# A graph attention layer on one core: maximum over 16 tiles first, GpSimd for most of y, chunk ends spread out

## The chip, the cores and the metric

The kernel runs on one core of a Trainium2 chip. Its engines are TensorE (PE in the profile, its weight loads PEld), VectorE (DVE), ScalarE (ACT), GpSimd (POOL) and the sync engine (SP), which here only starts DMAs. The metric is the time of one execution on the device in microseconds (us), lower is better. Three runs of the kernel before took 254.64, 254.96 and 255.4 us.

## The reference

```python
h = x @ W                                   # x: 4096 x 128, W: 128 x 128
s1, s2 = h @ a[:128, 0], h @ a[128:, 0]     # one score of each row as target, one as neighbour
e = leaky_relu(s1[:, None] + s2[None, :], 0.2)
att = softmax(where(adj > 0, e, -1e12), axis=1)     # adj: 4096 x 4096, int32
out = layernorm(x + elu(att @ h), axis=-1)
```

## The kernel before

exp(leaky_relu(s1 + s2)) is the larger of two products. Divided by a factor of the target row it becomes max(r, q) f, with r = exp(-0.8 s1 + ...) for the target, and q = exp(0.8 s2 + ...) and f = exp(0.2 s2 + ...) for the neighbour. So p = min(max(r, q), mask), with a mask of zeros and huge numbers, and the matrix product runs over p and y = [f h, f], whose last column gives the softmax's sum. A maximum of s2 stands in the exponents to keep them in range.

The 4096 target rows are four chunks of 1024 (c), the neighbours 32 steps of 128 (k). In each step VectorE makes p (128 x 1024) into a ring of eight (`weigh`, L635; in halves or quarters `weigh_piece`, L640), ACT makes the mask of two steps at a time from a 1 MB piece of adj (`mask`, L452), and TensorE adds p^T y for eight tiles into the PSUM (`add_up`, L939), two instructions a tile. VectorE can be eight steps ahead of TensorE, ACT's masks eight steps ahead of VectorE, and adj's DMAs, started by SP, four pieces ahead of ACT. Each engine takes its instructions in the order in which they are written; semaphores join them.

Ahead of the first step stands the start. TensorE computes h and both scores tile by tile (`sum_h`, L910) and the score rows of the first chunk (`sum_rows`, L917). VectorE copies scores and finds the maximum of s2 over 24 tiles; TensorE spreads it over the partitions (L930); VectorE makes the bias (L618 to L621), ACT the first r (L427), q, f, and y of the first steps (L439). The last eight tiles of s2 come later: the whole maximum (`late_peak`, `whole_top`) gives a new bias, r, q and f, the sums made with the old ones are kept scaled (`save_early`, L500) and y of the old tiles is scaled down (`drop_y`, L507). r of all rows goes by a transpose (L973) and GpSimd's DMAs through DRAM into all partitions (L328 to L332).

After the last step of a chunk, its end is done beside the first steps of the next: VectorE's `totals` behind step TOTALS_AT = 7 (L700 to L714), h_new on GpSimd (L355), exp on ACT (L467) behind the mask EXP_AT, `residual` (L723, L726) behind step RESIDUAL_AT of the second eight, `row_moments` (L732, L736) behind MOMENTS_AT, rstd on GpSimd (L364, L368), `normalise` (L742) behind RESULT_AT. The last chunk's end is split in six groups of tiles (TAIL), the first of three.

Of the kernel before, what the change touches and what calls it, by code (L numbers as in the profile page):

```python
# [30 lines left out]
ALU = mybir.AluOpType  # L31
# [28 lines left out]
EXP_AT = 1  # L60
RESIDUAL_AT, MOMENTS_AT, RESULT_AT = 3, 4, 6
EARLY = STEPS - TILES
PEAK_AT, TOP_AT, CUT_AT, TURNED_AT, SHARE_AT, HSUM_AT = 4, 7, 9, 13, 16, 27
PE_TOP_AT, PE_TURN_AT, PE_HSUM_AT = 5, 10, 20
# [18 lines left out]
def gat_layer(nc, x_rows, x_head, x_next, x_c1, x_c2, x_c3, packed, identity, adj, out, r_dram):  # L83
    with ExitStack() as ctx:
# [85 lines left out]
        def h_sums(c):  # L170

            return acc(1 if c == 1 else 0)

        def sums_of(c, k, n):

            if c == 0 and k < EARLY:
                return acc(1)[:, n]
            return last_sums_of(range(n, n + 1))[:, 0] if c == CHUNKS - 1 else acc(c)[:, n]
# [12 lines left out]
        wa_ps = ps[:, BANK:BANK + HW]  # L191
        early_max_ps = ps[:, 7 * BANK:7 * BANK + P]
        max_ps = ps[:, 2 * BANK:2 * BANK + P]
        s1_ps = (ps[:, 5 * BANK:5 * BANK + FIRST], ps[:, 6 * BANK - FIRST:6 * BANK], ps[:, 6 * BANK:7 * BANK])
        r_turned_ps = ps[0:STEPS, 0:P]
        hsum_ps = ps[:, BANK:BANK + P]
# [41 lines left out]
        own_r_landed = sem("own_r_landed")  # L238
        r_landed = sem("r_landed")
# [57 lines left out]
        def _(sp):  # L297
            sp.dma_start(weights[:], packed).then_inc(w_landed, 16)
            for i, piece in ((1, x_next), (2, x_c1), (3, x_c2), (4, x_c3)):
                lo, hi = PIECES[i]  # L300
                sp.dma_start(xT[:, lo:hi], piece).then_inc(xT_landed[i], 16)
            sp.dma_start(ident[:], identity).then_inc(ident_landed, 16)
            for k in range(PAIR):
                sp.dma_start(adj_ring[:, 0, k], adj[0][:, k]).then_inc(first_adj[k], 16)
# [20 lines left out]
        def _(pool):  # L325

            pool.wait_ge(r_rows_ready, 1)
            pool.dma_start(r_dram, r_turned_sb[:]).then_inc(r_stored, 16)  # L328
            pool.wait_ge(r_stored, 16)
            r_line = r_dram.rearrange("t p -> (t p)").unsqueeze(0)  # L330
            pool.dma_start(r[:, 0:ROWS], r_line[:, 0:ROWS].broadcast_to([P, ROWS])).then_inc(own_r_landed, 16)
            pool.dma_start(r[:, ROWS:N], r_line[:, ROWS:N].broadcast_to([P, N - ROWS])).then_inc(r_landed, 16)  # L332
# [9 lines left out]
            for c in range(2):  # L342
                pool.dma_start(x_sb[:, c], x_rows[c]).then_inc(x_landed[c], 16)
# [26 lines left out]
            for c in range(CHUNKS - 1):  # L370
                new_h(c, c, range(TILES))
                pool.wait_ge(part_ready, c + 1)
# [25 lines left out]
        def _(act):  # L398
# [14 lines left out]

            def copy_h(c):
                act.wait_ge(h_summed, c + 1)
                act.wait_ge(scores_copied, c + 1)
                nc.scalar.copy(y3[:, c * TILES:(c + 1) * TILES, 0:P], h_sums(c)[:, :, 0:P]).then_inc(h_copied[c], 1)

            sum_of_x(0)
            sum_of_x(1)  # L420
            copy_h(1)
            copy_h(2)

            def first_rows(piece):
# [7 lines left out]
            act.wait_ge(scores_copied, CHUNKS - 1)  # L432
# [46 lines left out]
            copy_h(3)  # L479
# [11 lines left out]
            def save_early():  # L491
# [42 lines left out]
            def behind_turn_2(s):
                if s == 0:
                    sum_of_x(3)
                else:
                    first_y(4 + s)

            def behind_turn_3(s):  # L540
                if s == BODY - 1:
                    save_early()

            def behind_chunk_0(s):
                if s < EARLY // TILES:
                    drop_y(s)
# [4 lines left out]
            for c in range(1, CHUNKS):  # L551
                turn_of_masks(c * TURNS, between=behind_chunk_0 if c == 1 else None)
# [31 lines left out]
        def _(dve):  # L584
# [11 lines left out]
            def copy_scores(c):  # L596
                dve.wait_ge(h_summed, c + 1)
                nc.vector.tensor_copy(scores[:, c * TILES:(c + 1) * TILES, :], h_sums(c)[:, :, P:HW]).then_inc(scores_copied, 1)

            def copy_h(c):  # L600
                nc.vector.tensor_copy(y3[:, c * TILES:(c + 1) * TILES, 0:P], h_sums(c)[:, :, 0:P]).then_inc(h_copied[c], 1)
# [3 lines left out]
            copy_scores(1)  # L605
            dve.wait_ge(scores_copied, 2)
            nc.vector.reduce_max(part_max[:, 0:1], s2[:, 0:2 * TILES], AX.X).then_inc(part_max_done, 1)
# [3 lines left out]
            dve.wait_ge(h_summed, 3)  # L611
            nc.vector.reduce_max(part_max[:, 1:2], h_sums(2)[:, :, P], AX.X).then_inc(part_max_done, 1)
# [3 lines left out]
            copy_scores(2)  # L616
# [27 lines left out]
            for piece, cols in enumerate(R_PIECES):  # L644
# [5 lines left out]
                if piece == 1:  # L650
                    copy_scores(CHUNKS - 1)
# [14 lines left out]
            def late_peak():  # L666

                dve.wait_ge(scores_copied, CHUNKS)
# [77 lines left out]
            for k in range(HALVED, STEPS):  # L746
# [4 lines left out]
                if k == EARLY:  # L751
                    dve.wait_ge(qf_ready, 1)
                    dve.wait_ge(own_r_landed, 16)
                if k < EARLY:
                    weigh(early_r[:], k, early_q[:, k:k + 1])
                else:
                    weigh(r[:, 0:ROWS], k, q[:, k:k + 1])
                if k == PEAK_AT:
# [3 lines left out]
                if k == CUT_AT:  # L762
                    dve.wait_ge(r_cols_raw, 1)
                    nc.vector.tensor_scalar(r_cols[:], r_cols[:], CUT, None, ALU.min).then_inc(r_cols_cut, 1)
                if k == TURNED_AT:
# [8 lines left out]
            for c in range(1, CHUNKS):  # L774
                rows = r[:, c * ROWS:(c + 1) * ROWS]
                if c == 1:
                    dve.wait_ge(r_landed, 16)
# [10 lines left out]
                def turn_of_steps(turn, between):  # L788
                    for k in range(PAIR * BODY):
# [3 lines left out]
                        weigh(rows, k, q[:, bass.ds(turn * (PAIR * BODY) + k, 1)])  # L793
# [3 lines left out]
                def last_stages(k):  # L797
                    if k == RESIDUAL_AT:
                        residual(c - 1, c - 1, range(TILES))
                    if k == MOMENTS_AT:  # L800
# [84 lines left out]
        def _(pe):  # L885
# [11 lines left out]
            def sum_h(c):  # L897

                if c == 0:
                    pe.wait_ge(xT_landed[0], 16)  # L900
                else:
                    pe.wait_ge(xT_landed[c + 1], 16)
                if c >= 2:
                    pe.wait_ge(h_copied[0 if c == 2 else 2], 1)
                    pe.wait_ge(scores_copied, 1 if c == 2 else 3)
                for n in range(TILES):
# [128 lines left out]
```

## Time and profile before

| | before |
|---|---|
| median of three runs | 254.96 us |
| profiled execution, its own time | 254.56 us |
| its span, first to last instruction | 252.8 us |
| PE busy | 243.7 us (96%) |
| DVE busy | 210.1 us (83%) |
| ACT busy | 154.2 us (61%) |
| POOL busy | 39.5 us (16%) |
| read from HBM | 73.60 MB, mean 300 GB/s |

An instruction's row names its line in the kernel, its output and inputs, and its shape. Matmuls are pipelined: a row's time is shorter than its count times the mean of one. "Idle before" is the time for which the engine had nothing to do ahead of the row, with what ended it. Of the reads, 67.1 MB are adj, which is read once; the rest are x, r and instructions.

### The profile page before, as it was taken

The page shows a single profiled execution, that of the slowest core. Times are in us where ns is not written, and L with a number is a line of the kernel's source. Part 1 is how long each engine was busy: PE and PEld are TensorE (multiplying, and loading weights), DVE is VectorE, ACT ScalarE, POOL GpSimd, SP SyncE. Part 2 cuts the span into 40 slices and gives each one's busy share as a digit, 9 for nine tenths or more (in the row PEclk, how much of TensorE's full clock was granted, in tenths as well). Part 3 has the DMA queues.
Part 4 walks back from the last instruction along what each step waited for, and adds up shares of the span by engine and source line. Part 5 has one row for each costly group of instructions (what it writes and reads, how often), then busy time and mean ns, then how long its engine had stood idle before and what let it go on. Part 6 is the DMA issues. An engine that isn't in the chain of part 4 may idle for free.

```text
span 252.8 us, 5568 instructions
## 1 busy us (share of the span) xinstructions
PE 243.7 (96%) x2146; PEld 240.9 (95%) x2146; DVE 210.1 (83%) x341; ACT 154.2 (61%) x155; POOL 39.5 (16%) x47
## 2 busy tenths in 40 slices
PE   8899999999999999899999999999999999999991
PEld 6799999999999998899999999999999999999991
DVE  1499989885689597999869998997679997998874
ACT  4399999937994194677830963775630863750352
POOL 0000011600001805000003142000003133000252
PEclk9999999999999999999999999999999999999997
DMA  6999999999999559999993299999982299600011
GB/s 185 412 412 354 430 351 388 375 427 419 426 420 384 214 169 424 373 430 428 417 421 162 83 399 422 333 388 424 390 283 105 66 379 410 231 3 0 0 54 34
DMA packets 12580, 75.99 MB, mean 301 GB/s; under 512 B 1408, under 2 KB 2448, under 8 KB 4368
## 3 DMA queue, kind: packets, MB, share of 16 engines
q1 hardware_dynamic: 11088, 69.67, 69.9%
q0 software_dynamic: 1328, 5.78, 6.0%
q8 instruction: 13, 0.21, 0.3%
q10 hardware_dynamic: 144, 0.26, 0.3%
q14 instruction: 7, 0.06, 0.1%
HBM read 73.60 MB, written 2.11 MB: 300 GB/s over the span
## 4 chain that ended last, share of the span: by engine, by line
PE 58%; ACT 12%; DVE 9%; DMA 7%; issue 7%; POOL 5%; SPq 0%; DVEq 0%; POOLq 0%; ACTq 0%
PE ps L939 56%; ACT mask_ring L452 6%; DMA adj_ring<-adj 5%; POOL h_new L355 3%; DMA xT<-x_c 2%; ACT y L439 2%; PE ps L910 2%; DVE p_ring L635 2%; POOL rstd L368 1%; ACT x_copy L411 1%; ACT early_sums L500 1%; DVE resid L857 1%; POOL rstd L388 1%; DVE num L714 1%; ACT y L507 1%
## 5 line engine op out<-in xcount | busy, mean ns | idle before, releaser
L939 PE MATMUL ps<-y,p_ring 128*128 128x129 f32 (+1 forms) x1984 | 223.7, 275 | 1.7 <-DVE p_ring L635 1.5
L939 PEld LDWEIGHTS ps<-y,p_ring 128*128 128x128 f32 x1984 | 222.5, 192 | 2.2 <-issue 2.0
L452 ACT ACTIVATE mask_ring<-adj_ring 128x2048 bf16<-128x2048 int32 x62 | 117.1, 1905 | 40.3 <-DVE p_ring L635 28.6
L635 DVE SCALAR_TENSOR_TENSOR p_ring<-r,q,mask_ring 128x1024 f32<-128x1024 f32 x100 | 126.0, 1311 | 15.6 <-PE ps L939 8.3
L355 POOL TENSOR_TENSOR h_new<-num,scale 128x1024 f32<-128x1024 f32 x3 | 12.0, 4000 | 105.5 <-issue 73.0
L635 DVE SCALAR_TENSOR_TENSOR p_ring<-early_r,early_q,mask_ring 128x1024 f32<-128x1024 f32 x20 | 24.8, 1278 | 1.5 <-ACT mask_ring L452 1.3
L467 ACT ACTIVATE exp_h<-h_new 128x1024 f32<-128x1024 f32 x3 | 3.2, 1058 | 29.4 <-POOL h_new L355 29.4
L742 DVE TENSOR_SCALAR res<-resid,moments,rstd 128x128 f32<-128x128 f32 x25 | 6.8, 341 | 5.4 <-POOL rstd L368 4.7
L439 ACT ACTIVATE y<-y 128x128 f32<-128x128 f32 x32 | 10.2, 390 | 0.0
L564 ACT ACTIVATE open_h<-ps 128x128 f32<-128x128 f32 (+1 forms) x6 | 1.9, 309 | 13.2 <-DVE floored L835 13.2
L910 PEld LDWEIGHTS ps<-weights,xT 128*128 128x128 f32 x64 | 7.4, 191 | 1.5 <-DMA xT<-x_c 1.0
L910 PE MATMUL ps<-weights,xT 128*128 128x130 f32 x64 | 7.9, 279 | 0.9 <-DMA xT<-x_c 0.8
L939 PE MATMUL ps<-y,xT 128*128 128x129 f32 x64 | 8.1, 275 | 0.0
L368 POOL TENSOR_TENSOR rstd<-var_eps,power 128x8 f32<-128x8 f32 x3 | 7.6, 2549 | 0.3
L939 PEld LDWEIGHTS ps<-y,xT 128*128 128x128 f32 x64 | 7.6, 192 | 0.0
L411 ACT ACTIVATE x_copy<-xT 128x1024 f32<-128x1024 f32 x4 | 4.2, 1052 | 3.9 <-DMA xT<-x_c 2.0
L328 POOL DMA_DIRECT2D r_dram<-r_turned_sb x1 | 0.8, 761 | 36.2 <-DVE r_turned_sb L767 36.2
L364 POOL TENSOR_SCALAR var_eps<-moments 128x8 f32<-128x8 f32 x3 | 3.5, 1153 | 17.2 <-DVE moments L736 17.2
L723 DVE SCALAR_TENSOR_TENSOR part_sum<-exp_h,x_sb 128x1024 f32<-128x1024 f32 x3 | 3.7, 1217 | 2.9 <-ACT exp_h L467 2.9
L640 DVE SCALAR_TENSOR_TENSOR p_ring<-early_r,early_q,mask_ring 128x512 f32<-128x512 f32 (+1 forms) x9 | 5.9, 691 | 0.2
L578 ACT ACTIVATE res<-resid,shift,rstd 128x128 f32<-128x128 f32 x7 | 3.2, 489 | 3.7 <-POOL shift L392 3.7
L383 POOL TENSOR_SCALAR var_eps<-moments 128x1 f32<-128x1 f32 (+1 forms) x5 | 1.2, 231 | 27.7 <-DVE moments L869 27.5
(102 smaller groups left out, 95.3 us busy)
## 6 DMA issues: line engine op xcount, KB each, us to landing
adj_ring<-adj SPq DMA_DIRECT2D x63, 1024.0 KB, 7.7
x_sb<-x_rows POOLq DMA_DIRECT2D x4, 512.0 KB, 11.5
xT<-x_c SPq DMA_DIRECT2D x3, 512.0 KB, 6.8
r<-r_dram POOLq DMA_DIRECT2D x1, 1536.0 KB, 13.6
out<-res POOLq DMA_DIRECT2D x3, 512.0 KB, 7.5
adj_ring<-adj SPq DMA_DIRECT2D x2, 512.0 KB, 8.5
r<-r_dram POOLq DMA_DIRECT2D x1, 512.0 KB, 8.0
out<-res SPq DMA_DIRECT2D x5, 64.0 KB, 1.6
```

Of the source, the lines that this page charges most:

```text
L355: nc.gpsimd.tensor_tensor(rows_of(h_new, tiles).rearrange("p (n c) -> p n c", c=P), rows_of(num, tiles).rearrange("p (n c) -> p n c", c=P) ...
L364: nc.gpsimd.tensor_scalar(var_eps[:, t], moments[:, t, 1], EPS, None, ALU.add).then_inc(var_ready, 1)
L368: nc.gpsimd.tensor_tensor(rstd[:, t], var_eps[:, t], power[:, t], ALU.pow).then_inc(rstd_ready, 1)
L411: nc.scalar.activation(x_copy[:], xT[:, c * ROWS:(c + 1) * ROWS], ACT.Identity, accum_out=x_part[:, c:c + 1]).then_inc(xsum_done, 1)
L439: return nc.scalar.activation(y3[:, t, 0:P], y3[:, t, 0:P], ACT.Copy, scale=y3[:, t, P:P + 1])
L452: nc.scalar.activation(mask_ring[:, s], adj_ring[:, s], ACT.Relu, scale=OPEN).then_inc(mask_ready, 1)
L635: nc.vector.scalar_tensor_tensor(p_tile, rows, q_col, m, ALU.max, ALU.min).then_inc(p_ready, 1)
L640: return nc.vector.scalar_tensor_tensor(p_ring[:, k, cols], early_r[:, cols], early_q[:, k:k + 1], m, ALU.max, ALU.min)
L723: nc.vector.scalar_tensor_tensor(part_sum[:, cols], exp_h[:, cols], 1.0, x_sb[:, c % 2, cols], ALU.min, ALU.add).then_inc(part_ready, 1)
L742: u = nc.vector.tensor_scalar(res[:, c % 2, cols], resid[:, cols], moments[:, n, 0:1], rstd[:, n:n + 1], ALU.subtract, ALU.mult)
L910: m = nc.tensor.matmul(h_sums(c)[:, n, 0:HW], xT[:, t * P:(t + 1) * P], w_ext, start=True, stop=True)
L939: m = nc.tensor.matmul(sums_of(c, k, n)[:, 0:YW], p_of(c, k)[:, n * P:(n + 1) * P], y_tile, start=(first and slot == 0), stop=True, skip_g ...
```

## The change

The first maximum is taken over 16 tiles instead of 24 (EARLY), so 16 steps use the first bias. TensorE sums the first chunk's score rows right behind its h; ACT copies them to r in SBUF and makes the first r from there, later the whole r of these rows from the same copy, in place of a DMA. h of the last two chunks lies three tiles to a bank; the last tile of h comes behind step 6. GpSimd scales y of steps 12 to 31 (`spread_y`) and does the scaling down; r is loaded chunk by chunk. At a chunk's end exp, residual, moments and result come 2 masks and 4 to 5 steps later, and VectorE's loop over steps is written out. Excerpts:

```diff
-EXP_AT = 1
-RESIDUAL_AT, MOMENTS_AT, RESULT_AT = 3, 4, 6
-EARLY = STEPS - TILES
+EXP_AT = 3
+RESIDUAL_AT, MOMENTS_AT, RESULT_AT = 7, 0, 3
+EARLY = 2 * TILES
...
-            for i, piece in ((1, x_next), (2, x_c1), (3, x_c2), (4, x_c3)):
+            for i, piece in ((1, x_next), (2, x_c1)):
...
             sp.dma_start(ident[:], identity).then_inc(ident_landed, 16)
+            for i, piece in ((3, x_c2), (4, x_c3)):
...
+            def spread_y(group):
...
+                if group * Y_GROUP >= EARLY:
+                    pool.wait_ge(qf_ready, 2)
+                    pool.wait_ge(h_copied[group * Y_GROUP // TILES], 1)
+                else:
+                    pool.wait_ge(early_qf_ready, 2)
+                    pool.wait_ge(h_copied[1], 1)
+                    pool.wait_ge(y_scaled, 1)
...
+                nc.gpsimd.tensor_tensor(y3[:, t, 0:P], y3[:, t, 0:P], f[:, t].unsqueeze(2).broadcast_to([P, Y_GROUP, P]), ALU.mult
+                                        ).then_inc(y_spread, 1)
...
+            pool.wait_ge(drop_ready, 1)
+            pool.wait_ge(p_used, EARLY)
+            for group in range(EARLY // TILES):
...
             for c in range(CHUNKS - 1):
                 new_h(c, c, range(TILES))
+                if c + 2 < CHUNKS:
+                    load_r(c + 2)
...
+            def keep_rows(b):
+
+                act.wait_ge(s1_summed, b + 1)
+                nc.scalar.copy(r[:, b * BANK:(b + 1) * BANK], s1_ps[b]).then_inc(rows_kept, 1)
...
+            def late_rows():
...
+                nc.scalar.activation(r[:, 0:ROWS], r[:, 0:ROWS], ACT.Exp, bias=q_bias[:], scale=-(1.0 - ALPHA)).then_inc(late_r_raw, 1)
...
             def late_peak():
 
-                dve.wait_ge(scores_copied, CHUNKS)
+                copy_scores(3)
+                dve.wait_ge(last_h_summed, 1)
...
-                turn_of_steps(1, last_stages)
-                with dve.Fori(2, TURNS - 1 if c == CHUNKS - 1 else TURNS) as turn:
-                    turn_of_steps(turn, None)
+                turn_of_steps(1, join_x)
+                turn_of_steps(2, last_stages)
+                if c < CHUNKS - 1:
+                    turn_of_steps(TURNS - 1, None)
...
-                if k >= Y_GROUP and k % Y_GROUP == 0:
+                if k in (Y_GROUP, 2 * Y_GROUP):
                     pe.wait_ge(y_scaled, k // Y_GROUP)
+                elif k > 2 * Y_GROUP and k % Y_GROUP == 0:
+                    pe.wait_ge(y_spread, k // Y_GROUP - 2)
...
+                if k == PE_LAST_H_AT:
+                    pe.wait_ge(h_copied[2], 1)
+                    h_tile(LAST_H).then_inc(last_h_summed, 1)
```

TensorE's order at the start. `weights,xT` is h with both scores, `xT,wa_wide` the score rows, `peak,ones_sq` the maximum, `y,p_ring` the steps, eight products each. Before, from the first h on:

```order
L910 MATMUL ps<-weights,xT 128x130 x24
L917 MATMUL ps<-xT,wa_wide 128x256 x2
L930 MATMUL ps<-peak,ones_sq 128x128
L917 MATMUL ps<-xT,wa_wide 128x256 x2
L910 MATMUL ps<-weights,xT 128x130 x8
L939 MATMUL ps<-y,p_ring 128x129 x48
L969 MATMUL ps<-peak,ones_sq 128x128
L939 MATMUL ps<-y,p_ring 128x129 x40
```

After, the same stretch:

```order
L989 MATMUL ps<-weights,xT 128x130 x8
L1000 MATMUL ps<-xT,wa_wide 128x512 x2
L989 MATMUL ps<-weights,xT 128x130 x12
L1016 MATMUL ps<-peak,ones_sq 128x128
L989 MATMUL ps<-weights,xT 128x130 x11
L1032 MATMUL ps<-y,p_ring 128x129 x56
L989 MATMUL ps<-weights,xT 128x130
L1032 MATMUL ps<-y,p_ring 128x129 x16
L1067 MATMUL ps<-peak,ones_sq 128x128
```

The score rows stand behind eight tiles of h instead of 24 and in one piece, the first maximum inside the third chunk's h, and one tile of h behind seven steps.

VectorE's order at the end of the first chunk, from the first weighing behind the totals on. `part_sum` and `resid` are the residual, `stats` and `moments` the moments, `res` the result. Before:

```order
L635 SCALAR_TENSOR_TENSOR p_ring<-r,q,mask_ring 128x1024 x4
L723 SCALAR_TENSOR_TENSOR part_sum<-exp_h,x_sb 128x1024
L726 SCALAR_TENSOR_TENSOR resid<-h_new,part_sum 128x1024
L635 SCALAR_TENSOR_TENSOR p_ring<-r,q,mask_ring 128x1024
L732 BN_STATS stats<-resid 128x6 x8
L736 BN_AGGR moments<-stats 128x2 x8
L635 SCALAR_TENSOR_TENSOR p_ring<-r,q,mask_ring 128x1024 x2
L742 TENSOR_SCALAR res<-resid,moments,rstd 128x128 x8
L635 SCALAR_TENSOR_TENSOR p_ring<-r,q,mask_ring 128x1024
```

After:

```order
L716 SCALAR_TENSOR_TENSOR p_ring<-r,q,mask_ring 128x1024 x8
L805 SCALAR_TENSOR_TENSOR part_sum<-exp_h,x_sb 128x1024
L808 SCALAR_TENSOR_TENSOR resid<-h_new,part_sum 128x1024
L716 SCALAR_TENSOR_TENSOR p_ring<-r,q,mask_ring 128x1024
L814 BN_STATS stats<-resid 128x6 x8
L818 BN_AGGR moments<-stats 128x2 x8
L716 SCALAR_TENSOR_TENSOR p_ring<-r,q,mask_ring 128x1024 x3
L824 TENSOR_SCALAR res<-resid,moments,rstd 128x128 x8
L716 SCALAR_TENSOR_TENSOR p_ring<-r,q,mask_ring 128x1024 x20
```

Eight weighings stand ahead of the residual instead of four, and three instead of two between moments and result.

GpSimd's order up to the end of the first chunk (`y<-y` with 4x128 is `spread_y`, `y<-y,drop` the scaling down). Before:

```order
L328 DMA r_dram<-r_turned_sb 32x128
L331 DMA r<-r_dram 128x1024
L332 DMA r<-r_dram 128x3072
L335 ISA
L335 TENSOR_TENSOR x_pair<-x_part 128x2
L337 TENSOR_TENSOR x_sum<-x_pair 128x1
L340 TENSOR_SCALAR x_sum_wide<-ones_sq,x_sum 128x128
L343 DMA x_sb<-x_rows 128x1024 x2
L355 TENSOR_TENSOR h_new<-num,scale 128x1024
```

After:

```order
L370 TENSOR_TENSOR y<-y 128x4x128 x2
L383 DMA r_dram<-r_turned_sb 32x128
L370 TENSOR_TENSOR y<-y 128x4x128
L378 DMA r<-r_dram 128x1024
L370 TENSOR_TENSOR y<-y 128x4x128 x2
L391 TENSOR_TENSOR x_pair<-x_part 128x2
L393 TENSOR_TENSOR x_sum<-x_pair 128x1
L396 TENSOR_SCALAR x_sum_wide<-ones_sq,x_sum 128x128
L402 TENSOR_SCALAR y<-y,drop 128x8x129 x2
L403 DMA x_sb<-x_rows 128x1024
L415 TENSOR_TENSOR h_new<-num,scale 128x1024
```

Five groups of y and two scalings down stand around the store and the load of r, ahead of the load of x's rows and of h_new; the own rows' load and the one of three chunks are gone from here.

## Rows read from the trace of the kernel before

**Rows 1.** Windows: stretch, length, busy us per engine (instructions), clock, DMA share, GB/s.
```profile
0.00:15.37 15.37, 13.44 (x93) 11.43 (x94) 5.69 (x21) 7.74 (x14) 0.19 (x4) 1.00 0.89 322
102.20:225.50 123.30, 123.30 (x1105) 123.30 (x1106) 111.61 (x149) 71.94 (x40) 14.87 (x9) 1.00 0.79 311
```

**Rows 2.** Waits of PE: line <- releaser: us in total, times, longest.
```profile
PE ps L939 <- DVE p_ring L635: 1.5, 1, 1.5
...
PE ps L910 <- DMA xT<-x_c: 0.8, 1, 0.8
```

**Rows 3.** Chain that ended last: start, length, what.
```profile
102.10 131.59 PE ps L939 x1176
```

**Rows 4.** Timeline of PE: start, us, engine, line, out<-in, count, [idle before].
```profile
4.83 2.05 PE L910 MATMUL ps<-weights,xT 128*128 128x130 f32 x16
...
7.72 3.84 PE L910 MATMUL ps<-weights,xT 128*128 128x130 f32 x32 [0.84 <-DMA xT<-x_c]
...
11.40 1.03 PE L917 MATMUL ps<-xT,wa_wide 128*128 128x256 f32 x4
...
12.37 0.46 PE L930 MATMUL ps<-peak,ones_sq 128*128 128x128 f32 x2
...
15.37 1.06 PE L939 MATMUL ps<-y,p_ring 128*128 128x129 f32 x8
...
16.59 7.63 PE L939 MATMUL ps<-y,p_ring 128*128 128x129 f32 x65 [0.16 <-DVE p_ring L640]
```

**Rows 5.** Timeline, DVE and ACT, the same stretch.
```profile
9.82 0.17 DVE L598 COPY scores<-ps 128x16 f32<-128x16 f32 x1 [1.59 <-PE ps L910]
...
10.08 1.01 ACT L417 COPY y<-ps 128x1024 f32<-128x1024 f32 x1 [1.22 <-DVE scores L598]
...
11.60 0.17 DVE L612 TENSOR_REDUCE part_max<-ps 128x1 f32<-128x8 f32 x1 [0.81 <-PE ps L910]
...
11.87 0.35 DVE L615 SCALAR_TENSOR_TENSOR peak<-ident,part_max,peak 128x128 f32<-128x128 f32 x1
...
12.87 0.29 DVE L618 TENSOR_REDUCE early_top<-ps 128x1 f32<-128x128 f32 x1 [0.56 <-PE ps L930]
...
13.38 0.47 ACT L427 ACTIVATE early_r<-ps,early_q_bias 128x256 f32<-128x256 f32 x1
...
15.69 2.08 DVE L640 SCALAR_TENSOR_TENSOR p_ring<-early_r,early_q,mask_ring 128x512 f32<-128x512 f32 x3
```

**Rows 6.** Timeline, end of the first chunk: DVE, POOL, ACT, PE.
```profile
81.02 4.86 DVE L635 SCALAR_TENSOR_TENSOR p_ring<-r,q,mask_ring 128x1024 f32<-128x1024 f32 x4
...
81.25 6.39 POOL L355 TENSOR_TENSOR h_new<-num,scale 128x1024 f32<-128x1024 f32 x1 [32.47 <-DVE num L714]
...
87.68 1.06 ACT L467 ACTIVATE exp_h<-h_new 128x1024 f32<-128x1024 f32 x1 [8.58 <-POOL h_new L355]
...
94.77 1.19 POOL L364 TENSOR_SCALAR var_eps<-moments 128x8 f32<-128x8 f32 x1 [3.88 <-DVE moments L736]
...
98.63 2.14 DVE L742 TENSOR_SCALAR res<-resid,moments,rstd 128x128 f32<-128x128 f32 x8 [1.58 <-POOL rstd L368]
...
102.10 2.16 PE L939 MATMUL ps<-y,p_ring 128*128 x17 [1.50 <-DVE p_ring L635]
```

**Rows 7.** Timeline, end of the third chunk: DVE, POOL.
```profile
193.56 6.51 DVE L635 SCALAR_TENSOR_TENSOR p_ring<-r,q,mask_ring 128x1024 f32<-128x1024 f32 x4
...
193.79 2.81 POOL L355 TENSOR_TENSOR h_new<-num,scale 128x1024 f32<-128x1024 f32 x1 [38.07 <-issue]
...
211.88 15.63 DVE L635 SCALAR_TENSOR_TENSOR p_ring<-r,q,mask_ring 128x1024 f32<-128x1024 f32 x13
```

**Rows 8.** Timeline: a small GpSimd operation while VectorE weighs.
```profile
46.16 1.53 POOL L340 TENSOR_SCALAR x_sum_wide<-ones_sq,x_sum 128x128 f32<-128x128 f32 x1
```

**Rows 9.** Page part 6, issues from GpSimd: KB each, us to landing.
```profile
r<-r_dram POOLq DMA_DIRECT2D x1, 512.0 KB, 8.0
```

**Rows 10.** Page part 5, y on ACT: busy, mean ns, idle before.
```profile
L439 ACT ACTIVATE y<-y 128x128 f32<-128x128 f32 x32 | 10.2, 390 | 0.0
```

More of the change, by code:

```diff
@@ L237, in gat_layer @@
         r_stored = sem("r_stored")
-        own_r_landed = sem("own_r_landed")
-        r_landed = sem("r_landed")
+        rows_kept = sem("rows_kept")
+        late_r_raw = sem("late_r_raw")
+        late_r_ready = sem("late_r_ready")
+        last_h_summed = sem("last_h_summed")
+        last_h_copied = sem("last_h_copied")
+        y_spread = sem("y_spread")
+        r_landed = [sem(f"r_landed{c}") for c in range(1, CHUNKS)]
         r_raw = sem("r_raw")
@@ L340, in _ @@
             nc.gpsimd.tensor_scalar(x_sum_wide[:], ones_sq[:], x_sum[:], None, ALU.mult).then_inc(xsum_spread, 1)
-            for c in range(2):
-                pool.dma_start(x_sb[:, c], x_rows[c]).then_inc(x_landed[c], 16)
+            pool.wait_ge(drop_ready, 1)
+            pool.wait_ge(p_used, EARLY)
+            for group in range(EARLY // TILES):
+                t = slice(group * TILES, (group + 1) * TILES)
+                nc.gpsimd.tensor_scalar(y3[:, t, 0:YW], y3[:, t, 0:YW], drop[:], None, ALU.mult).then_inc(y_dropped, 1)
+            pool.dma_start(x_sb[:, 0], x_rows[0]).then_inc(x_landed[0], 16)
             def rows_of(tensor, tiles):
@@ L551, in _ @@
             for c in range(1, CHUNKS):
[L552 removed]
+                turn_of_masks(c * TURNS)
                 turn_of_masks(c * TURNS + 1, c - 1)
@@ L896, in _ @@
             pe.wait_ge(wa_set, 1)
[L897 to L906, printed above, removed]
-                    t = c * TILES + n
-                    if t * P == HALF:
-                        pe.wait_ge(xT_landed[1], 16)
-                    m = nc.tensor.matmul(h_sums(c)[:, n, 0:HW], xT[:, t * P:(t + 1) * P], w_ext, start=True, stop=True)
-                m.then_inc(h_summed, 1)
@@ L913, in sum_rows, with h_tile @@
[L913 to L923 removed]
+            def h_tile(t):
+                return nc.tensor.matmul(h_home(t), xT[:, t * P:(t + 1) * P], w_ext, start=True, stop=True)
@@ new lines, in _ @@
+            pe.wait_ge(xT_landed[0], 16)
+            for t in range(TILES):
+                if t * P == HALF:
+                    pe.wait_ge(xT_landed[1], 16)
+                m = h_tile(t)
+            m.then_inc(h_summed, 1)
+            pe.wait_ge(wa1_spread, 1)
+            for b in range(2):
+                nc.tensor.matmul(s1_ps[b], wa1_wide[:], xT[:, b * BANK:(b + 1) * BANK], start=True, stop=True).then_inc(s1_summed, 1)
+            pe.wait_ge(h_copied[0], 1)
+            pe.wait_ge(scores_copied, 1)
@@ new lines, in _ @@
+            pe.wait_ge(xT_landed[2], 16)
+            for t in range(TILES, 2 * TILES):
+                m = h_tile(t)
+            m.then_inc(h_summed, 1)
+            pe.wait_ge(rows_kept, 2)
+            pe.wait_ge(xT_landed[3], 16)
+            for t in range(2 * TILES, 3 * TILES):
+                m = h_tile(t)
+                if t == 2 * TILES + EARLY_MAX_AT:
+                    pe.wait_ge(consts_set, 1)
+                    pe.wait_ge(peak_set, 2)
+                    nc.tensor.matmul(early_max_ps, ones_sq[:], peak[:], start=True, stop=True).then_inc(early_max_spread, 1)
@@ L934, in add_up @@
+            for t in range(3 * TILES, LAST_H):
+                m = h_tile(t)
+            m.then_inc(h_summed, 1)
             def add_up(c, k, tiles, y_tile, first):
                 for n in tiles:
-                    slot = LAST_HOME[n][1] if c == CHUNKS - 1 else n % 2
+                    slot = LAST_HOME[n][1] if c == CHUNKS - 1 else n % 3 if c == 0 and k < EARLY else n % 2
                     m = nc.tensor.matmul(sums_of(c, k, n)[:, 0:YW], p_of(c, k)[:, n * P:(n + 1) * P], y_tile,
```

192 lines of the change are left out of this document (114 added, 78 removed).

## The prediction

> **What bounds the kernel now.** I read the windows first, then the waits of PE, the chain, the timeline of the start, and last the timeline at the ends of chunks. The windows show TensorE busy for all of 123.30 us between 102.20 and 225.50, at a granted clock of 1.00, its 2.4 GHz level, while VectorE is busy 111.61 and ScalarE 71.94 of them [rows 1]. The chain has 1176 records in 131.59 us, 0.112 us each [rows 3]. A step (one 128-row block of neighbours against eight tiles, two records a tile) is 16 records, 1.79 us, and 128 steps are 229 us of a span of 252.8. So the change can be worth something in three places only: before the first step, where TensorE waits between steps, and behind the last p.
>
> The waits of PE name 1.5 us for VectorE's p, once, and 0.8 us for x [rows 2]. At the start, h of two chunks begins at 7.72 behind the 0.84 us wait for x, then come s1 rows (four records, 1.03 us, twice), the maximum at 12.37 and the last chunk of h; the first step starts at 15.37, stops, and goes on at 16.59 with 0.16 us of waiting for p [rows 4]. Beside that runs a chain that is as long: h, maximum, top, bias, ACT's exponential, VectorE's p [rows 5]. At the end of the first chunk VectorE weighs four steps (81.02 to 85.88), then sits until GpSimd's h_new (81.25 to 87.64) and ACT's exp are there, adds x, weighs one, takes moments, weighs two, waits 1.58 us for rstd, and scales; step 15 of the second chunk comes late and TensorE idles 1.50 us [rows 6]. In the third chunk the same work costs TensorE nothing [rows 7].
>
> The sum is made against the profiled execution: 254.56 us, 1.8 us more than its span, and 0.40 below the median of the three runs shown (254.96).
>
> **Chunk ends spread out.** TensorE entered the second chunk 15 steps before 100.60 (102.10 less the wait), so at 100.60 - 15 x 1.79 = 73.75. After the change VectorE weighs eight steps behind the totals instead of four: 4.86 / 4 = 1.22 us each, 81.0 + 9.7 = 90.7. Residual, one weighing and moments took from the end of exp (88.74) to GpSimd's first operation on the moments (94.77), 6.0 us [rows 6]: 96.7. Three weighings go to 100.4, GpSimd's 3.9 us (94.77 to 98.63) to 100.6, the scaling's 2.1 to 102.7 [rows 6], and step 20's p is there at 104.0. TensorE wants it at 73.75 + 20 x 1.79 = 109.6. Slack 5.6 us where before 1.5 were missing. If h_new gets through only when VectorE stops at 90.7, 1.8 us more (it ended 87.64, VectorE had stopped at 85.88 [rows 6]) and the exp's 1.06 still leave 2.8. So the wait goes: 1.5 us gained; at worst 0.
>
> The third chunk and the tail pay with cover. There steps 16 to 28 of the fourth chunk are weighed back to back, 15.63 / 13 = 1.20 us each from 211.88 [rows 7], to 227.5, and four more end at 232.3. TensorE's last group starts with step 20, at 102.10 + 69 x 1.79 = 225.6, and takes three tiles of each of 12 steps, 6 x 0.112 = 0.67 us a step, so it wants the last p at 225.6 + 11 x 0.67 = 233.0: slack 0.7. The change leaves VectorE the same operations, holds it about 0.6 us behind a full ring (eight steps ahead at most) and saves most of the 1.6 us wait for rstd, since three weighings now stand between. I take 0; if that saving fails, TensorE waits up to 0.5.
>
> **The start.** TensorE now sums the first chunk's score rows (two 512-wide products) behind the first chunk of h, into the 0.84 us in which it waited for x [rows 4]. Four records of 512 cost what eight of 256 did: 2 x 1.03 less the overlap, 1.75 us. So 6.75 + 1.75 = 8.5, then h of the second chunk. Before, VectorE read that h 2.10 us after its start (7.72 to 9.82 [rows 4, 5]): now 10.6. It was the third chunk that had to be read, at 11.60; from there to the maximum's product were 0.77 us (12.37). One copy of scores now stands between, 0.1: 10.6 + 0.77 + 0.1 = 11.47, that is 0.9 earlier. TensorE has put half of the third chunk's h there (8.5 + 12 x 2 x 0.12 = 11.4) and hardly waits. The rest follows at its old distance: top (12.87), bias, ACT (13.38) [rows 5], each 0.9 earlier, provided ACT has done two copies of rows, a sum of x and a copy of h by 12.5: a copy of this size took 1.01 [rows 5], so 3.1 to 3.4 us from 8.0 and two short waits, near 12.0. VectorE's first p rows also lose a copy of scores (0.12). TensorE meanwhile does the other half of the chunk and seven tiles of the last: 11.5 + 0.25 + 0.96 + 1.68 = 14.4 against 15.37. Both arms come out about 1.0 earlier; the eighth tile moves behind step 6 and gives 0.24 of that back, and VectorE's 2.08 us for three half steps [rows 5] still paces the second half of step 0. I take 0.85 us gained, ends 0.4 (if ACT or the mask's data pace it) and 1.2.
>
> Behind it one point comes close. With 0.4 us of halts in step 0, TensorE ends step 6 at 14.4 + 0.4 + 7 x 1.79 = 27.3 and step 8, with the tile of h between, at 31.1. VectorE waits behind step 10's p for the maximum that follows: 0.5 to its top (12.37 to 12.87), 0.5 to the bias (13.38) [rows 4, 5], 32.1, and step 11's p at 33.4. TensorE needs it at 31.3 + 2 x 1.79 = 34.9. Slack 1.5; costed at nothing, and 0 to 1 if ACT's masks, which I can't place as closely, come late.
>
> **y on GpSimd.** Five of eight groups of y, 20 of 32 tiles at 0.39 us [rows 10], leave ACT: 7.8 us it need not do, and three drops. ACT isn't on the path, so nothing is gained directly. GpSimd's new form isn't in the trace. Nearest is h_new, the same multiplication by a broadcast column at twice the size: 2.81 us in the third chunk and 6.39 in the first [rows 6, 7], so 1.4 to 3.2 for one group (below that nothing in the trace speaks). VectorE pays too: its four weighings there took 6.51 us instead of 4.86 [rows 6, 7], 1.65 lost, 0.8 for half the size. The first group starts when ACT has scaled y of steps 4 to 7, near 21, and hits step 5's p, which has next to no slack at the start: a stall of 0 to 0.5, I take 0.15. The others lie where VectorE is 1.6 us or more ahead and gaining 0.57 us a step (1.79 - 1.22). In queue order behind them stand the store of r, its load (8.0 us for one chunk [rows 9], issued near 46 and wanted near 60), the sum of x (a 128-wide operation took 1.53 [rows 8]) wanted by TensorE after step 24 near 34.9 + 14 x 1.79 = 60, and two drops wanted near 72.7: 1.5 to 6.4 each from the nearest rows [rows 6, 8], begun near 54. All fit unless GpSimd is held up for long.
>
> The Trainium skill has a rule on this pair: SBUF — State Buffer, section Who interferes with whom, says a VectorE operation with two inputs in SBUF and a GpSimd operation that reads SBUF exclude each other, and the one that starts first holds the port to its end. The third chunk agrees (1.65 us lost by VectorE), the first doesn't: GpSimd there outwaited all four weighings. By the rule each group would wait for one weighing at most and the sum would stay as below; by the first chunk's row it is the slower rival.
>
> **r.** Own rows of r are now kept in SBUF from the scores and made anew by ACT (1.05) and VectorE (two cuts of 0.43): VectorE pays 0.86 us once, inside its lead. One 512 KB load is dropped and the others spread over chunks, wanted 15 us or more after issue; 0.
>
> **Sum.** 254.56 - 1.50 - 0.85 + 0.15 = 252.36. The profiled execution was 0.40 below the median, the new one may lie anywhere among its runs; I add 0.25 and predict 252.6.
>
> **Rivals.**
> 1. The front gives nothing: the first p is paced by ACT or by the mask's data rather than by the maximum, or step 5 is hit by GpSimd in full. For it: VectorE is busy without a gap there. Against: every link of the chain starts from h of an earlier chunk. 254.56 - 1.50 + 0.25 = 253.3.
> 2. The wait at the chunk's end only moves, since residual now comes four steps later and GpSimd has more to do. For it: the first chunk's 6.39 us. Against: 2.8 us of slack even then. 254.56 - 0.85 + 0.25 = 254.0.
> 3. Slower: GpSimd can't get in while VectorE weighs back to back. The group for steps 16 to 19 can start only when q and f are there, near 33; VectorE from then on weighs without a gap until its ring is full. TensorE reaches step 16 near 34.9 + 5 x 1.79 = 43.9 and waits; VectorE, three steps ahead, fills up to step 23, from 41 on 7 x 1.2 + 0.9 = 50.3, GpSimd then needs 0.9, 51.2: 7.3 us. It decides from the point where that group is held over 10 us. For it: the first chunk's h_new, held over four weighings. Against: chunks two and three, where it got in behind one. 252.6 + 7.3 = 259.9.
>
> **Chances.** Forecast 0.63, first rival 0.18, second 0.10, third 0.09. A difference under 0.3% (0.76 us, so from 254.2 to 255.7) is what a measurement of this kernel can't tell from none. Faster has the first two cases and most of the third: 0.86; no change gets 0.06; slower the third rival less a tenth, 0.08. The range takes in the two smaller rivals and, below, a start gained in full with no stall (254.56 - 1.50 - 1.2 = 251.9, less 0.6, a good half of the spread of the runs of before, 254.64 to 255.4): 251.3 to 254.5.
>
> **What would show it.** Right: the wait of PE for p gone around 100; first step's product near 14.4 and step 4 about 1 us earlier; GpSimd's y groups 1.4 to 3.2 us each; an unbroken PE from about 16 to 223 but for 0.2. Wrong: a PE wait naming y from POOL, a wait at steps 4 to 11, or a new one in the last group; the start at 15 or later would fail the second term, a hole near 100 the first.

## The result, and the profile after

The changed kernel takes 252.31 us (median of 4 runs, 252.21 to 252.63); the kernel before took 254.8 us beside it (4 runs, 254.22 to 255.4). The ratio is 0.9886, 95% interval 0.9837 to 0.9935: faster by 1.1%. Forecast were 252.6 us and a range of 251.3 to 254.5. The profiled execution took 252.63 us with a span of 250.8, against 254.56 and 252.8.

Windows of the kernel after, cut as [rows 1]: from the start to the first step, and 123.30 us from step 15 of the second chunk on (length, busy us of each engine with its instructions, clock, DMA share, GB/s).

```profile
0.00:14.59 14.59, 13.53 (x88) 11.25 (x89) 5.14 (x19) 7.58 (x15) 0.19 (x4) 1.00 0.89 322
100.25:223.55 123.30, 123.30 (x1107) 123.30 (x1106) 109.96 (x152) 69.10 (x38) 16.01 (x11) 1.00 0.80 308
```

The waits of PE in the kernel after, all there are (those of before are [rows 2]):

```profile
PE ps L979 <- DVE warm L660: 1.1, 1, 1.1
PE ps L1032 <- DVE p_ring L721: 0.3, 1, 0.3
```

The 1.5 us for p and the 0.8 us for x are gone; what is left is a 1.1 us wait ahead of h, which kernels with the old start have too, and the halt inside step 0. In the chain of waits after (start, us, what) the steps run unbroken from 61.11 to 231.75, across the place where [rows 3] begins:

```profile
61.11 170.64 PE ps L1032 x1528
```

Counted by TensorE's records (16 a step), step 4 starts at 22.61 (before 23.05), step 10 at 33.81 (33.99), step 15 of the second chunk at 100.25 (102.10), the last sixteen records at 243.40 (245.34). So of 1.94 us, 0.44 are gained up to step 4, 0.26 lost by step 10, 1.67 gained up to the second chunk's step 15, and 0.09 after it. The rows behind the first two of these follow.

Timeline of the start in the kernel after (start, us, engine, line, what, [idle before]): PE, then ACT, then DVE, the rows that answer to [rows 4, 5].

```profile
5.12 2.40 PE L989 MATMUL ps<-weights,xT 128*128 128x130 f32 x16
7.36 1.88 PE L1000 MATMUL ps<-xT,wa_wide 128*128 128x512 f32 x4
9.08 2.84 PE L989 MATMUL ps<-weights,xT 128*128 128x130 f32 x24
11.83 0.46 PE L1016 MATMUL ps<-peak,ones_sq 128*128 128x128 f32 x2
...
14.59 1.30 PE L1032 MATMUL ps<-y,p_ring 128*128 128x129 f32 x8
...
12.85 0.51 ACT L504 ACTIVATE early_r<-r,early_q_bias 128x256 f32<-128x256 f32 x1 [0.43 <-DVE early_q_bias L701]
...
14.11 1.10 ACT L504 ACTIVATE early_r<-r,early_q_bias 128x256 f32<-128x256 f32 x2
...
14.63 2.69 DVE L721 SCALAR_TENSOR_TENSOR p_ring<-early_r,early_q,mask_ring 128x256 f32<-128x256 f32 x4
```

The maximum's product is 0.54 earlier, the first step 0.78. But ACT has r's second half only at 15.21, VectorE makes p of it after that, and step 0's second half starts at 16.14, 0.45 earlier than the 16.59 of [rows 4].

Timeline at the end of the first chunk in the kernel after: DVE, POOL, ACT (before: [rows 6]).

```profile
78.61 7.26 DVE L716 SCALAR_TENSOR_TENSOR p_ring<-r,q,mask_ring 128x1024 f32<-128x1024 f32 x6
86.23 3.67 DVE L716 SCALAR_TENSOR_TENSOR p_ring<-r,q,mask_ring 128x1024 f32<-128x1024 f32 x2 [0.37 <-PE ps L1032]
89.82 1.21 DVE L805 SCALAR_TENSOR_TENSOR part_sum<-exp_h,x_sb 128x1024 f32<-128x1024 f32 x1
...
99.67 2.14 DVE L824 TENSOR_SCALAR res<-resid,moments,rstd 128x128 f32<-128x128 f32 x8 [0.39 <-POOL rstd L428]
...
78.85 8.78 POOL L415 TENSOR_TENSOR h_new<-num,scale 128x1024 f32<-128x1024 f32 x1 [17.14 <-DVE num L796]
...
87.66 1.06 ACT L542 ACTIVATE exp_h<-h_new 128x1024 f32<-128x1024 f32 x1 [9.84 <-POOL h_new L415]
```

Two things differ from [rows 6]. VectorE no longer sits idle ahead of the residual, and waits 0.39 for rstd instead of 1.58. And it comes to this place 2.41 us earlier (78.61 against 81.02), which no term of the sum had. I call slack the time from the end of a p to the start of its step on TensorE. At step 15 of the second chunk it is 10.36 us, at step 20 (the forecast's 5.6) 6.18.

At the third chunk (before: [rows 7]) GpSimd takes 2.81 us again; VectorE's last weighings follow without a gap:

```profile
191.85 2.81 POOL L415 TENSOR_TENSOR h_new<-num,scale 128x1024 f32<-128x1024 f32 x1 [32.60 <-issue]
...
215.40 9.65 DVE L716 SCALAR_TENSOR_TENSOR p_ring<-r,q,mask_ring 128x1024 f32<-128x1024 f32 x8
224.97 4.86 DVE L716 SCALAR_TENSOR_TENSOR xT<-r,q,mask_ring 128x1024 f32<-128x1024 f32 x4
```

The last p is there at 229.83; worked out as in the forecast (last group from step 20 on, 223.53 + 11 x 0.67) it is wanted at 230.9.

GpSimd's new work in the kernel after:

```profile
21.13 2.07 POOL L370 TENSOR_TENSOR y<-y 128x512 f32<-128x512 f32 x1 [20.68 <-ACT y L516]
33.57 1.30 POOL L370 TENSOR_TENSOR y<-y 128x512 f32<-128x512 f32 x1 [10.37 <-ACT y L564]
...
41.53 3.42 POOL L370 TENSOR_TENSOR y<-y 128x512 f32<-128x512 f32 x1
...
54.24 6.91 POOL L402 TENSOR_SCALAR y<-y,drop 128x1032 f32<-128x1032 f32 x2
```

### The profile page after: what moved, and what is told of

The parts are those of the page before. It is cut to its first block, busy times and chain, and to the rows that moved or that the text cites. A ratio compares the mean times of both kernels' runs of the same rounds, so it can differ in the third digit from the quotient of the medians.

```text
span 250.8 us, 5487 instructions
## 1 busy us (share of the span) xinstructions
PE 244.0 (97%) x2142; PEld 241.0 (96%) x2142; DVE 218.1 (87%) x345; ACT 148.8 (59%) x138; POOL 60.2 (24%) x55
## 4 chain that ended last, share of the span: by engine, by line
PE 90%; DVE 3%; ACT 2%; POOL 2%; issue 2%; POOLq 0%; DVEq 0%
PE ps L1032 86%; PE ps L989 2%; PE ps L979 1%; POOL rstd L452 1%; PE ps L1000 1%; DVE resid L947 1%; ACT exp_h L644 1%; DVE stats L955 1%; DVE part_sum L941 0%; ACT early_r L504 0%; ACT res L653 0%; POOL minus_mean L448 0%; DVE p_ring L721 0%; DVE moments L959 0%; POOL var_eps L447 0%
## 5 line engine op out<-in xcount | busy, mean ns | idle before, releaser
L716 DVE SCALAR_TENSOR_TENSOR p_ring<-r,q,mask_ring 128x1024 f32<-128x1024 f32 x108 | 141.3, 1356 | 12.7 <-PE ps L1032 12.6
L415 POOL TENSOR_TENSOR h_new<-num,scale 128x1024 f32<-128x1024 f32 x3 | 14.4, 4796 | 81.7 <-issue 64.5
L370 POOL TENSOR_TENSOR y<-y 128x512 f32<-128x512 f32 x5 | 8.8, 1779 | 31.1 <-ACT y L516 20.7
L716 DVE SCALAR_TENSOR_TENSOR p_ring<-early_r,early_q,mask_ring 128x1024 f32<-128x1024 f32 x12 | 16.3, 1395 | 0.0
L402 POOL TENSOR_SCALAR y<-y,drop 128x1032 f32<-128x1032 f32 x2 | 6.9, 3464 | 0.0
L814 DVE BATCH_NORM_STATS2 stats<-resid 128x6 f32<-128x128 f32 x24 | 4.9, 277 | 0.0
```

The costliest lines, as they stand in the source:

```text
L370: nc.gpsimd.tensor_tensor(y3[:, t, 0:P], y3[:, t, 0:P], f[:, t].unsqueeze(2).broadcast_to([P, Y_GROUP, P]), ALU.mult).then_inc(y_spread, 1)
L402: nc.gpsimd.tensor_scalar(y3[:, t, 0:YW], y3[:, t, 0:YW], drop[:], None, ALU.mult).then_inc(y_dropped, 1)
L415: nc.gpsimd.tensor_tensor(rows_of(h_new, tiles).rearrange("p (n c) -> p n c", c=P), rows_of(num, tiles).rearrange("p (n c) -> p n c", c=P) ...
L716: nc.vector.scalar_tensor_tensor(p_tile, rows, q_col, m, ALU.max, ALU.min).then_inc(p_ready, 1)
L814: u = nc.vector.bn_stats(stats[:, n], resid[:, n * P:(n + 1) * P])
```

## The experiments

Each was timed in five rounds beside the kernel before: 254.41 us (e1 to e4), 254.5 (e5 to e8) and 254.8 (e9, e10).

**e1: the changed kernel again, unchanged.** How much of the start is the run's?

> The changed kernel once more, as the yardstick for the runs beside it and as a second profile of its start. Expected 252.3 us (2.3 to 2.6 below before). Theory: the start of the first profile was held by what landed late, TensorE's first h at 5.12 instead of 4.83; here step 4 should begin 0.2 to 0.4 us earlier than the 22.61 seen, and the step behind the late tile of h should still be 0.24 later than that. Rival: the start is paced by VectorE and ACT whatever lands, step 4 again at 22.6.

252.32 us, ratio 0.991 (0.9876 to 0.9943). PE's start in this run:

```profile
5.06 2.05 PE L989 MATMUL ps<-weights,xT 128*128 128x130 f32 x16
6.95 1.88 PE L1000 MATMUL ps<-xT,wa_wide 128*128 128x512 f32 x4
8.67 2.84 PE L989 MATMUL ps<-weights,xT 128*128 128x130 f32 x24
11.42 0.46 PE L1016 MATMUL ps<-peak,ones_sq 128*128 128x128 f32 x2
```

The first h takes 2.05 instead of 2.40 us, because the granted clock rose to 1.00 (2.4 GHz) at 4.46 and not at 5.87. The expectation put the late start down to what landed late, but the first h itself starts only 0.06 us earlier here. Everything behind follows the clock: maximum at 11.42, step 4 at 22.20. So 0.4 us at the start belong to the run, and terms of that size can't be read from one pair of profiles.

**e2: the changed kernel with the chunk ends back.**

```diff
-EXP_AT = 3
-RESIDUAL_AT, MOMENTS_AT, RESULT_AT = 7, 0, 3
+EXP_AT = 1
+RESIDUAL_AT, MOMENTS_AT, RESULT_AT = 3, 4, 6
```

with all three stages in the second eight steps.

> The changed kernel with the ends of chunks where they were before (exp behind the second mask, residual behind step 11, moments behind 12, result behind 14). Theory A: the wait of 1.5 us near 100 went for two reasons, each enough: the ends are spread, and VectorE leaves the first chunk's totals at 78.6 instead of 81.0, since ACT and the masks are ahead. Then four weighings to 83.5, h_new 1.8 later, exp, residual 88.8, weighing and moments 92.3, rstd 96.2, scaling 98.3, step 47's p at 99.6 against TensorE's 100.25: no wait, the time of the changed kernel, 252.3 within 0.3. Theory B: the spreading alone removed it; the wait returns with 1.2 to 1.7 us, 253.5 to 254.0.

252.86 us, ratio 0.9925 (0.9899 to 0.9951), still without the wait, as theory A has it, but 0.26 us above its range. End of the first chunk, POOL and DVE:

```profile
79.15 6.38 POOL L415 TENSOR_TENSOR h_new<-num,scale 128x1024 f32<-128x1024 f32 x1 [17.28 <-DVE num L796]
...
86.66 1.23 DVE L805 SCALAR_TENSOR_TENSOR part_sum<-exp_h,x_sb 128x1024 f32<-128x1024 f32 x1 [2.88 <-ACT exp_h L542]
```

It is the end of [rows 6] again, with VectorE's 2.88 us of idling, only 2.1 us earlier; slack at step 15 is 0.73. Something else in the change also removes the wait.

**e3: the kernel before with the chunk ends spread out, nothing else.** The same numbers set the other way, in the old kernel, and the loop over steps written out.

> The kernel before with nothing changed but the ends of chunks, spread as in the change (and VectorE's loop over steps written out, which that needs). Theory A and B both: the wait near 100 goes, 1.5 to 1.7 us less than before, 253.1 to 253.3. Rival: without the freed ACT, VectorE is too late for that and the wait only moves: within 0.4 of before.

252.18 us, ratio 0.9899 (0.9856 to 0.9942): all of the gain, and 0.9 us less than either theory gave. The wait of PE for p that is left, the halt in step 0:

```profile
PE ps L943 <- DVE p_ring L640: 0.2, 1, 0.2
```

DVE and POOL at the end of the first chunk:

```profile
81.44 9.65 DVE L635 SCALAR_TENSOR_TENSOR p_ring<-r,q,mask_ring 128x1024 f32<-128x1024 f32 x8
...
81.68 11.17 POOL L355 TENSOR_TENSOR h_new<-num,scale 128x1024 f32<-128x1024 f32 x1 [34.56 <-DVE num L714]
```

Here VectorE comes as late as before (81.44), and h_new is held through all eight weighings. Slack is 8.86 at step 15 and 1.71 at step 20, its least: the case that the forecast priced at 2.8. It is enough. And nothing is left for the start to explain: this kernel's step 10 starts at 33.51 with the old start, earlier than the changed kernel's 33.81.

**e4: e2 with y and its scaling down on ScalarE again.** Is VectorE early in e2 because ScalarE, relieved of y, makes masks sooner?

```diff
-            spread_y(3)
-            spread_y(4)
...
+                first_y(4 + s)
...
+                turn_of_masks(c * TURNS, between=behind_chunk_0 if c == 1 else None)
```

> The changed kernel with the ends of chunks as before and with all of y scaled, and scaled down, by ACT, so that only the start and r are changed. Theory A: VectorE is late at the totals again (80 to 81) and the wait returns with 0.8 to 1.7 us: 253.1 to 254.0, the start's gain left. Rival C: not ACT's relief but the start or the smaller load of r put VectorE ahead; no wait, 252.3.

252.47 us, ratio 0.9911 (0.9881 to 0.9942). VectorE leaves the totals at 78.70, slack 0.73, no wait. ScalarE's relief isn't it; that theory of mine fell.

**e5: the kernel before, GpSimd's loads spread.** r of the last two chunks and x's rows of the second are issued behind h_new, as in the changed kernel; nothing else.

```diff
-            pool.dma_start(r[:, ROWS:N], r_line[:, ROWS:N].broadcast_to([P, N - ROWS])).then_inc(r_landed, 16)
+            load_r(1)
...
-            for c in range(2):
-                pool.dma_start(x_sb[:, c], x_rows[c]).then_inc(x_landed[c], 16)
+            pool.dma_start(x_sb[:, 0], x_rows[0]).then_inc(x_landed[0], 16)
...
                 new_h(c, c, range(TILES))
+                if c + 2 < CHUNKS:
+                    load_r(c + 2)
+                if c == 0:
+                    pool.dma_start(x_sb[:, 1], x_rows[1]).then_inc(x_landed[1], 16)
```

> The kernel before with nothing changed but GpSimd's loads: r of the third and fourth chunk and x's rows of the second are issued behind h_new, as in the change, so 1.5 MB less go ahead of adj's pieces near 45 to 57. In the profile before, ACT's masks waited 3.8 and 1.9 us for adj there, and VectorE left the totals at 81.0; with the start and r changed but chunk ends and y as before it left them near 78.7 and the wait near 100 was away with 0.73 us to spare. Theory D: the loads ahead of adj made VectorE late; here it leaves the totals 1 to 2.4 us earlier and the wait of 1.5 shrinks to 0 to 0.5: 1.0 to 1.7 below before. Rival: ACT's three drops and 24 early steps made it late; the wait stays at 1.2 or more, within 0.4 of before.

252.08 us, ratio 0.9907 (0.9882 to 0.9933): all of the gain again, by another way, 2.4 us where at most 1.7 were expected. ScalarE's masks and VectorE's first operation of the totals, in the kernel before:

```profile
56.23 1.91 ACT L452 ACTIVATE mask_ring<-adj_ring 128x2048 bf16<-128x2048 int32 x1 [3.81 <-DMA adj_ring<-adj]
59.99 1.91 ACT L452 ACTIVATE mask_ring<-adj_ring 128x2048 bf16<-128x2048 int32 x1 [1.85 <-DMA adj_ring<-adj]
...
77.30 1.23 DVE L700 TENSOR_TENSOR early_sums<-early_sums,ps 128x1032 f32<-128x1032 f32 x1
```

and in e5:

```profile
54.48 1.91 ACT L461 ACTIVATE mask_ring<-adj_ring 128x2048 bf16<-128x2048 int32 x1 [2.19 <-DMA adj_ring<-adj]
57.53 1.91 ACT L461 ACTIVATE mask_ring<-adj_ring 128x2048 bf16<-128x2048 int32 x1 [1.13 <-DMA adj_ring<-adj]
...
74.91 1.22 DVE L709 TENSOR_TENSOR early_sums<-early_sums,ps 128x1032 f32<-128x1032 f32 x1
```

Before, 1.5 MB of r (the last three chunks) and 1 MB of x are issued between 43 and 49, while adj's pieces are under way; the first chunk's 512 KB of r goes ahead of them in both kernels. ScalarE waits 3.81 and 1.85 us for adj, VectorE for its masks, and VectorE comes 2.4 us later to the totals than in e5. With 512 KB of each there, ScalarE waits 2.34 us less in these two places, and the totals start 2.39 earlier: a wait of 1.5 becomes a slack of 0.74.

**e6: e4 with the loads of r and x back too.** What is left of the change are the start, the sixteen early steps, the rows of r kept in SBUF and VectorE's loop written out.

> The changed kernel with chunk ends, y on ACT and also GpSimd's loads as before (three chunks of r in one load, x's rows of two chunks behind it); only the start, the 16 early steps and the own rows of r are changed. Theory D: adj comes late, masks wait 3 us or more near 50 to 60, VectorE leaves the totals 1 us or more later than the 78.7 of the run with spread loads, and with 0.73 us to spare there the wait returns with 0.3 to 1.5: 252.8 to 254.0. Rival: the 16 early steps or the freed ACT gave the lead; totals near 78.7, no wait, 252.4.

254.85 us (253.24 to 256.62), ratio 1.0027 (1.0001 to 1.0052): no gain, and 0.85 us above the expected range. In the profiled execution, its fastest, PE waits for p again. ScalarE waits for adj, which between 44 and 66 us it doesn't in e4, and VectorE begins the weighings behind the totals 0.93 us later than in e4 (78.70):

```profile
PE ps L1040 <- DVE p_ring L719: 0.8, 1, 0.8
...
60.98 1.91 ACT L516 ACTIVATE mask_ring<-adj_ring 128x2048 bf16<-128x2048 int32 x1 [2.19 <-DMA adj_ring<-adj]
...
79.63 4.86 DVE L719 SCALAR_TENSOR_TENSOR p_ring<-r,q,mask_ring 128x1024 f32<-128x1024 f32 x4
```

Its step 10 starts at 33.25, the earliest of all profiles, and this one execution took 1.32 us less than the profiled one before; the median shows nothing of it. Since the loop is written out here too, writing it out isn't what removes the wait in e3.

**e7: the changed kernel, score rows behind h's second chunk.** Summed eight tiles later, and ScalarE's copies of them with it.

> The changed kernel with the score rows of the first chunk summed behind h's second chunk instead of its first. Theory S: they fill time in which TensorE must wait anyway, for x or for VectorE's copy of the first chunk's h out of the same banks (1.2 us); without them h's second chunk starts hardly earlier, the rows then hold the third chunk back until ACT has copied them, and the first maximum comes 1.8 to 2.2 us later, as does every step: 254.1 to 254.5. Rival: the start has slack ahead of VectorE's p, at most 0.3 later.

254.75 us, ratio 1.0012 (0.9991 to 1.0033), 0.25 us above theory S's range. Two waits appear, and step 4 starts at 25.09, 2.48 later than in the changed kernel:

```profile
PE ps L989 <- DVE y L683: 1.4, 1, 1.4
...
PE ps L989 <- ACT r L481: 0.7, 1, 0.7
```

So the place behind the first chunk's h matters in this layout, where the second chunk's h goes into banks out of which VectorE must have copied the first: the rows fill the 1.4 us that TensorE otherwise waits for this copy. It is a loss avoided, not a gain over the old start.

**e8: the changed kernel without three of VectorE's cuts of r,** two of the first r and one of the whole r of these rows. The mask is opened to the cut itself, so that the minimum does both; this relies on adj being 0 or 1.

> The changed kernel without VectorE's three cuts of r (two of 0.43 us inside the first steps, one of 0.68 later): ACT's masks hold the cut value itself, 2^88, so that the minimum with the mask cuts as before, for an adj of zeros and ones. Theory T: behind step 0 TensorE's own work paces the start, since between 16.14 and step 4 it idles 0.2 us only; 0.1 to 0.3 us gained, no clear difference. Rival V: VectorE paces it, so its 1.0 us less moves step 4 by 0.7 to 1.0: 251.4 to 251.6.

252.5 us, ratio 0.992 (0.9893 to 0.9946). Slack at step 4 is 1.11 and step 4 starts at 22.57 (22.61 in the changed kernel): 0.86 us less for VectorE at the start buys nothing. Behind step 0 it is TensorE that paces the start.

**e9: the kernel before with both remedies,** e3's and e5's edits together.

> The kernel before with both of the parts that each removed the wait alone: chunk ends spread out, and GpSimd's loads of r's last two chunks and of the second chunk's x rows issued behind h_new. Theory A (the gain is the removed wait and nothing else, so the second remedy adds slack and no time): the same as with either part alone, 251.8 to 252.6 us, within 0.3% of the changed kernel, no PE wait for p, and a slack of p at step 47 of 8.5 to 11 us as in the changed kernel (10.36). Rival (the two parts add, since the r and x loads ahead of adj cost something of their own): 250.5 to 251.5.

252.08 us (251.75 to 252.66), ratio 0.9877 (0.9837 to 0.9917). Slack is 10.84 at step 15 and at step 20, the least there, 3.70. The two don't add: with the wait gone, TensorE has nothing more to save in the middle.

**e10: the changed kernel, y and its scaling down on ScalarE.**

> The changed kernel with y and its scaling down on ScalarE again, all else unchanged. Theory (GpSimd's y neither costs nor gains anything, as it is off the path on either engine): 251.9 to 252.7 us, within 0.3% of the changed kernel, no PE wait for p or y. Rival 1 (GpSimd's y costs VectorE the port, and so TensorE time): 251 to 251.7. Rival 2 (ScalarE then makes masks late): a PE wait of 0.5 us or more for p somewhere in steps 4 to 31, 253 or more.

252.61 us (251.9 to 252.84), ratio 0.9892 (0.9852 to 0.9932), no wait for p or y. Step 5 has 0.76 us of slack instead of 0.12. GpSimd's y takes slack where there was some, and no time.

## Why the prediction was right, point by point

**Chunk ends: right, and the cause shown.** The wait went, and with it 1.67 us between two profiles (forecast 1.50). Step 20's p came at 103.01 (forecast 104.0) and its slack was 6.18 (5.6). That these agree so well is partly luck: the forecast has VectorE at 81.0 behind the totals, and it came at 78.61. In e3, without that lead, the slack is 1.71, below even the 2.8 of the forecast's worse case. It is still enough, so e3 shows that this part alone does it. What the forecast missed is that the change holds a second remedy, which it costed at nothing: "One 512 KB load is dropped and the others spread over chunks, wanted 15 us or more after issue; 0". e5 shows it worth the same alone, e6 that without both the wait is back, e9 that both together are worth no more than one. The wait needed only 1.5 us, and either part supplies it.

**The start: the term that was mis-sized, 0.85 forecast, about 0 measured.** The step that failed is the use of "the 0.84 us in which it waited for x". Of the four profiles with the old start (before, e3, e5, e9) only that of before has this wait. There the granted clock rose early, at 4.15 us, and by the trace the second chunk of x landed late, at 7.68; in e3, e5 and e9 the clock rose at 5.16, 6.58 and 5.11, x landed between 6.83 and 6.89, and TensorE never waited for it. The new start gains where the clock rises early: step 4 starts at 22.20 in e1 (rise at 4.46) and at 22.08 in e6 (4.03), against 23.05 in before, and x landed at 7.41 and 7.39 there, when TensorE was already at the score rows. It gains nothing where the clock rises late: 22.94 in e2 (6.56) against 22.92 in e5 (6.58), and at step 10 it is 0.28 behind (34.15, 33.87).

Four profiles have the old start (before, e3, e5, e9) and six the new one without e8's edit (after, e1, e2, e4, e6, e10). Their means are 22.77 and 22.54 for step 4, 33.71 and 33.73 for step 10. So on the mean 0.23 is gained, and the late tile of h, two records in 0.22 us behind step 6, gives it back. The medians show no gain either: the three kernels with the old start and no wait for p in the middle take 252.08 to 252.18 us, the six with the new start and no such wait (e7 left out) 252.31 to 252.86. How often the clock rises early in executions without a profile isn't known. Within the start, the maximum was forecast at 11.47 (11.83, and 11.42 in e1) and the first step at 14.4 (14.59, 14.18); beyond it, step 0's second half waits for ScalarE's r, which the forecast named only as the lower end's reason.

**Why the total held all the same.** Two errors offset each other here, which is luck: the start gave next to nothing, and by the medians the wait's end gave more than forecast. The medians of the nine kernels without the wait (e7 left out) lie 1.6 to 2.7 us below before's, 2.2 on the mean. That is more than the 1.67 that the pair of profiles shows for the wait, and makes up for most of the missing 0.85. The two kernels that keep the wait scatter most, 253.28 to 256.9 for before and 253.24 to 256.62 for e6; each of the others stays within 1.4 us. A wait whose length follows the landing of adj would do that, and the profiled executions (wait 0.8 in 253.24 us, 1.5 in 254.56) point that way, but none of the long executions was profiled: argued, not shown.

**y on GpSimd: 0.15 forecast, 0 measured.** The first group did hit step 5's p, 1.92 us instead of 1.28, and left 0.12 of slack. One group took 1.0 (two in 2.06) to 3.4 us (forecast 1.4 to 3.2), the two scalings down 6.91 together. e10 shows no time in it.

**The tail and r's cuts: right.** The last p had about 1.1 us (forecast 0.7), and e8 shows that the cuts lie in slack.

**The rivals.** The first (front gives nothing) was right about the front and wrong about the total, 253.3. The second fell: no wait moved. The third, GpSimd held out by back-to-back weighings, did not happen to y, but it did to h_new: 8.78 us in after, 11.17 in e3, over six and eight weighings, where [rows 6] have 6.39 over four. It stayed harmless only since slack there was 8.55 and 4.09 at the next step behind the residual.

## What to carry to other kernels

Where one engine is busy to the end, a short wait late in the program is the sum of lateness collected on the way to it, and any of several edits that return as much removes it whole: look for the earliest place where the late engine loses time (here ScalarE waiting for adj, whose DMAs share the time with loads not wanted for 60 us or more), and don't add up the remedies. A gap at the start that rests on a landing or on the clock's rise is to be seen in a second execution before it is priced, and two starts are to be compared at a like rise of the clock. Before a change of many parts is believed, run each part alone: here a few lines (e3 or e5) gave what the whole change gave.

## What the runs showed of the hardware

- GpSimd's multiplication over 128 x 1024 ended 1.76 us behind the end of VectorE's unbroken weighings in before (85.88, 87.64), after (85.87, 87.63) and e3 (91.09, 92.85), after four, six and eight of them; at the third chunk it got in behind one and took 2.81. The Trainium skill (SBUF — State Buffer, section Who interferes with whom) says that the one that starts first holds the port to its end; these rows show that the one outside may also miss the boundaries between instructions. When it gets in and when it misses stays open.
- TensorE's granted clock rose from 1.2 to 2.4 GHz at different times in nearly equal starts: between 4.03 us (e6) and 6.58 (e5) in the twelve profiles, though TensorE ran its warm-up products from 1.06 on in all of them. The first eight tiles of h took 2.05 us with the rise at 4.46 (e1), 2.40 at 5.87 (after) and 2.74 at 6.56 (e2); their records start 0.21 us apart ahead of the rise and 0.11 behind it.
